# A selective scan's constants loaded one stage earlier, with its first gains and last gates moved to VectorE in quarters

**Profile.** One profiled execution on the slowest core, in us unless ns is written; L12 is line 12 of the kernel. 1 busy time (PEld: TensorE's weight loads), 2 busy tenths in 40 slices (PEclk: granted clock), 3 DMA queues, 4 the chain that ended last, 5 costly groups with the idle time before them and its releaser, 6 DMA issues. The chain is left out here.

```text
span 4411.0 us, 61379 instructions
## 1 busy us (share of the span) xinstructions
PE 3800.8 (86%) x19906; PEld 1928.2 (44%) x19906; DVE 2989.2 (68%) x3917; ACT 2359.5 (53%) x4824; POOL 2261.8 (51%) x2624
## 2 busy tenths in 40 slices
PE   8699999999999999953999999968677777776699
PEld 2333333333333333313988888833233333332266
DVE  5567788788878878823433333347498999999743
ACT  4477777777777777741443333336344444444243
POOL 2434553543322222216777777785576777776400
PEclk8899999999999999976999999979788999998899
DMA  5632232231121122114999999954111111111000
GB/s 184 187 96 74 67 89 57 70 79 47 48 73 52 40 70 57 42 36 138 340 329 327 323 327 323 294 227 167 64 36 38 43 43 43 43 42 42 24 30 24
DMA packets 239648, 511.40 MB, mean 116 GB/s; under 512 B 48525, under 2 KB 118051, under 8 KB 233100
## 3 DMA queue, kind: packets, MB, share of 16 engines
q1 hardware_dynamic: 195676, 422.92, 30.5%
q0 software_dynamic: 39056, 76.24, 5.7%
q10 hardware_dynamic: 4608, 8.39, 0.5%
HBM read 411.17 MB, written 104.60 MB: 117 GB/s over the span
## 5 line engine op out<-in xcount | busy, mean ns | idle before, releaser
L764 DVE TENSOR_REDUCE attn_part_max<-attn_score_q 128x2 f32<-128x1024 f32 (+1 forms) x1152 | 1298.2, 1162 | 307.0 <-PE attn_score_q L1007 204.0
L906 ACT ACTIVATE attn_prob<-attn_score 128x512 f32<-128x512 f32 (+3 forms) x2304 | 1158.6, 566 | 394.2 <-PE attn_score L1045 390.0
L1045 PE MATMUL attn_score<-attn_q_rows,attn_k_rows 99*128 99x512 bf16 (+3 forms) x2304 | 746.3, 365 | 4.1 <-ACT attn_prob L906 4.1
L1924 POOL TENSOR_TENSOR mb_gain<-mb_dtx,mb_b_row 128x2048 f32<-128x2048 f32 x128 | 579.1, 4525 | 285.6 <-DVE mb_h L1970 268.9
L1970 DVE TENSOR_TENSOR_SCAN mb_h<-mb_decay,mb_last,mb_gain 128x512 f32<-128x512 f32 x512 | 617.9, 1266 | 81.9 <-ACT mb_decay L1854 29.6
L1063 PE MATMUL attn_acc<-attn_prob,attn_v_all 128*32 128x512 f32 (+3 forms) x4608 | 623.6, 569 | 4.9 <-DVE attn_part_max L764 4.1
L1854 ACT ACTIVATE mb_decay<-mb_dt,mb_a_col 128x512 f32<-128x512 f32 x512 | 349.8, 686 | 422.4 <-DVE mb_h L1970 419.1
L1782 PE MATMUL mb_ps_y<-mb_ch,mb_ident 128*128 128x512 f32 x1024 | 555.0, 694 | 1.9 <-DVE mb_ch L1978 1.9
L1007 PE MATMUL attn_score_q<-attn_k_rows,attn_q_rows 96*128 96x512 bf16 x1792 | 534.8, 379 | 11.5 <-DVE attn_v_all L755 5.9
L1045 PEld LDWEIGHTS attn_score<-attn_q_rows,attn_k_rows 99*128 99x128 bf16 x2304 | 216.5, 97 | 648.7 <-ACT attn_prob L906 414.8
L1297 PE MATMUL exp_ps_h<-exp_x_k,exp_w_gu 128*128 128x128 f32 x3840 | 483.7, 276 | 0.0
(11 more groups left out here) (274 smaller groups left out, 4930.2 us busy)
## 6 DMA issues: line engine op xcount, KB each, us to landing
exp_w_gu<-in_gate_up SPq DMA_DIRECT2D x320, 512.0 KB
csin_got<-y_rows SPq DMA_DIRECT2D x32, 1024.0 KB
mb_b_row<-b_rows SPq DMA_DIRECT2D x128, 256.0 KB
exp_w_dn<-in_down SPq DMA_DIRECT2D x320, 64.0 KB
num_rows<-attn_acc_sb SPq DMA_DIRECT2D x128, 128.0 KB
attn_half<-num_rows SPq DMA_DIRECT2D x32, 512.0 KB, 6.1
qk_rows<-qkv_part SPq DMA_DIRECT2D x32, 384.0 KB
attn_q_rows<-qk_rows SPq DMA_DIRECT2D x128, 96.0 KB
```

The costliest lines, as they stand in the source:

```text
L764: dve.tensor_reduce(part_max[:, p % PART_RING, 2 * a:2 * a + 2, q:q + 1], score_q[:, item % 2, :, 0:width], AX_X, ALU.max).then_inc(max_ta ...
L906: act.activation(prob[:, s % 2, r, lo:CH], score[:, item % 3, lo:CH], ACT.Exp, scale=DH ** -0.5).then_inc(score_taken, 1)
L1045: pe.matmul(score[:, item % 3, lo:CH], k_rows[0:ROWS + 3, k0:k0 + P], q_rows[0:ROWS + 3, p % Q_RING, lo:CH], start=True, stop=True).then_i ...
L1924: pool.tensor_tensor(gain[:, g % 2], dtx[:, c % 2], b_row[:, g % RING, :].unsqueeze(1).to_broadcast([P, KI, CH]), ALU.mult).then_inc(gain_ ...
```

**Old kernel.**

| | before |
|---|---|
| median of 3 runs | 4406.68 us (4405.6 to 4408.85) |
| the profiled execution's own time | 4412.75 us |
| its span in the trace | 4411.0 us |
| mean granted clock of TensorE | 0.94 of full speed |
| PE busy | 3800.8 us (86%) |
| DVE busy | 2989.2 us (68%) |
| ACT busy | 2359.5 us (53%) |
| POOL busy | 2261.8 us (51%) |

**Reference program.**

```python
xz = einsum('bld,ed->ble', layernorm(x), in_proj_w)
x_p, z = split(xz, 2, axis=-1)                  # 512 channels each
xs = silu_conv(x_p, conv_w, conv_b)
dt = softplus(xs @ dt_w.T + dt_b)               # one rate per channel and token
Bp, Cp = xs @ B_proj_w.T, xs @ C_proj_w.T       # 16 states
A = -exp(A_log)

def step(h, inp):                               # over the tokens
    dt_t, B_t, x_t, C_t = inp
    a = exp(dt_t[..., None] * A)
    b = dt_t[..., None] * B_t[:, None, :] * x_t[..., None]
    h = a * h + b
    return h, einsum('bdn,bn->bd', h, C_t)

y = ys + D_param * xs
y = y * silu(z)
x = x + y @ out_proj_w.T
```

**Patch.** The scan's constants get tiles that live through both stages, and the stage `csin` loads them behind its first six tiles of rows; the ring `got` has 6 tiles instead of 8. ScalarE converts the selection matrix and makes the decay rates in the third chunk of `csin`. In `mb` no engine waits for constants. The first state's rates, inputs and gain are made by VectorE, quarter by quarter, each just ahead of its scan, and ScalarE makes the first two decays between the softplus passes. In the last chunk VectorE also finishes and gates each quarter as soon as its sum in PSUM is complete, the last two gates' inputs are loaded early into a free buffer, and TensorE forms the two output products side by side in two banks.

```diff
-    GOT = 2 * TPC
+    GOT = 6
     with Stage(nc, "csin") as s:
-        ident = s.sb("ident", [P, P])
+        ident = scan["ident"]
+        a_log = s.sb("a_log", [P, KI, NS])
+        sel_f32 = xs_t[0:BC, KI - 1, T - NS * P:].rearrange("p (n m) -> p n m", n=NS)
...
                 for dst, src in ((w_in[:], w["w_in"]), (taps[:], w["taps"]), (bias[:], w["conv_b"])):
                     sp.dma_start(dst, src).then_inc(loaded, 16)
+                for dst, name in ((sel_f32, "sel_c"), (a_log[:], "a_log"), (scan["skip"][:], "skip"), (scan["w_dt"][:], "w_dt"),
+                                  (scan["w_bc"][:], "w_bc"), (scan["bias"][:], "dt_b"), (scan["w_out"][:], "w_out")):
+                    sp.dma_start(dst, w[name]).then_inc(scan_loaded, 16)
...
+                def scan_constants():
+                    act.wait_ge(scan_loaded, 16 * 7)
+                    act.activation(scan["sel"][:], sel_f32, ACT.Copy)
+                    act.activation(scan["a_col"][:], a_log[:], ACT.Exp).then_inc(a_exp, 1)
+                    act.wait_ge(a_exp, 1)
+                    act.activation(scan["a_col"][:], scan["a_col"][:], ACT.Copy, scale=-1.0).then_inc(a_exp, 1)
...
+                    if c == 2:
+                        scan_constants()
                     take_x(c, 2)
...
@@ mamba, SyncE @@
-                for dst, name in ((ident[:], "ident"), (sel_f32, "sel_c"), (a_log[:], "a_log"), (skip[:], "skip"),
-                                  (w_dt[:], "w_dt"), (w_bc[:], "w_bc"), (bias[:], "dt_b"), (w_out[:], "w_out")):
-                    sp.dma_start(dst, w[name]).then_inc(w_loaded, 16)
...
+                    if c == NCH - 1 and m >= 2:
+                        sp.wait_ge(dt_done, NCH * KI)
+                        to = mag[:, m % 2, :]
...
@@ mamba, TensorE @@
-                pe.wait_ge(w_loaded, 16 * 8)
...
-                    mm.then_inc(y_added, 1)
+                        if g == STATES - 1:
+                            mm.then_inc(y_last, 1)
+                    if g < STATES - 1:
+                        mm.then_inc(y_added, 1)
...
-                for m in range(KD):
-                    spare_bank(("out", NCH - 1, m))
+                pe.wait_ge(misc_free, len(order))
+                for k in range(KI):
+                    pe.wait_ge(gated_last, k + 1)
+                    for m, bank in enumerate((misc, ps_c)):
+                        mm = pe.matmul(bank[:], w_out[:, k, m * P:(m + 1) * P], xs_t[:, k, cols(NCH - 1)],
+                                       start=(k == 0), stop=(k == KI - 1))
+                        if k == KI - 1:
+                            mm.then_inc(out_last, 1)
...
@@ mamba, ScalarE @@
                 copy_bc(0)
+                act.wait_ge(zeroed, 1)
                 for m in range(KI):
                     softplus(0, m)
                     softplus_log(0, m)
-                act.wait_ge(a_ready, 1)
-                act.wait_ge(zeroed, 1)
-                decays(0, range(2))
+                    if 1 <= m <= 2:
+                        decays(0, range(m - 1, m))
...
@@ mamba, GpSimd @@
-                for m in range(KI):
-                    rates(0, m)
+                pool.wait_ge(gain_first, KI)
+                pool.nop().then_inc(gain_ready, 1)
                 for g in range(STATES):
                     c, n = divmod(g, NS)
-                    make_gain(g)
+                    if g >= 1:
+                        make_gain(g)
...
-                for m in range(KI):
-                    gate(NCH - 1, m)
...
@@ mamba, VectorE @@
+                def first_gain(m):
+                    d = dt[:, 0, m, :]
+                    dve.wait_ge(log_ready, m + 1)
+                    dve.tensor_tensor(d, d, mag[:, m % 2, :], ALU.add).then_inc(dt_done, 1)
+                    dve.wait_ge(dt_done, m + 1)
+                    dve.tensor_tensor(dtx[:, 0, m, :], d, xs_t[:, m, cols(0)], ALU.mult).then_inc(dtx_ready, 1)
+                    dve.wait_ge(dtx_ready, m + 1)
+                    dve.wait_ge(b_loaded[0], 16)
+                    dve.tensor_tensor(gain[:, 0, m, :], dtx[:, 0, m, :], b_row[:, 0, :], ALU.mult).then_inc(gain_first, 1)
...
                     for m in range(KI):
                         i = g * KI + m
+                        if g == 0:
+                            first_gain(m)
+                            dve.wait_ge(gain_first, m + 1)
                         dve.wait_ge(decay_ready, i + 1)
                         dve.tensor_tensor_scan(h[:, m, :], decay[:, i % 2, :], gain[:, g % 2, m, :],
                                                last[:, n, m:m + 1], ALU.mult, ALU.add).then_inc(h_ready, 1)
...
-                finish(NCH - 1)
-                for m in range(KD):
-                    add_out(NCH - 1, m)
+                c = NCH - 1
+                for m in range(KI):
+                    y_c = xs_t[:, m, cols(c)]
+                    dve.wait_ge(y_last, m + 1)
+                    dve.scalar_tensor_tensor(out=y_c, in0=y_c, scalar=skip[:, m:m + 1], in1=ps_y[:, m, :], op0=ALU.mult,
+                                             op1=ALU.add).then_inc(y_step, 1)
+                    dve.wait_ge(y_step, m + 1)
+                    dve.wait_ge(z_loaded[m % 2], 16 * ((c * KI + m) // 2 + 1))
+                    dve.tensor_tensor(y_c, y_c, z[:, m, :] if m < 2 else mag[:, m % 2, :], ALU.mult).then_inc(gated_last, 1)
+                for m, bank in enumerate((misc, ps_c)):
+                    x_c = x_t[:, m, cols(c)]
+                    dve.wait_ge(out_last, m + 1)
+                    dve.tensor_tensor(x_c, x_c, bank[:], ALU.add)
```

More of the change, by code:

```diff
@@ L47 @@
 EPS = 1e-5
+SCAN_CONSTS = [("ident", [P, P], F32), ("w_dt", [P, KI, DI], F32), ("w_bc", [P, KI, P], F32), ("w_out", [P, KI, D], F32),
+               ("bias", [P, KI], F32), ("skip", [P, KI], F32), ("a_col", [P, KI, NS], F32), ("sel", [BC, NS, P], BF16)]
 def ds(start, size):
@@ L1323, in _, with combine_scan_in @@
                         down(t - 2)
-def combine_scan_in(nc, w, yt_dram, x_t, xs_t, z_dram):
+def combine_scan_in(nc, w, yt_dram, x_t, xs_t, z_dram, scan):
     LEAD = TAPS - 1
     TPC = CH // P
-    GOT = 2 * TPC
+    GOT = 6
     with Stage(nc, "csin") as s:
-        ident = s.sb("ident", [P, P])
+        ident = scan["ident"]
+        a_log = s.sb("a_log", [P, KI, NS])
+        sel_f32 = xs_t[0:BC, KI - 1, T - NS * P:].rearrange("p (n m) -> p n m", n=NS)
         got = s.sb("got", [P, GOT, TOPK, D])
@@ L1354, in combine_scan_in @@
         const_ready = s.sem("const_ready")
+        scan_loaded = s.sem("scan_loaded")
+        a_exp = s.sem("a_exp")
         gathered = [s.sem(f"gathered{v}") for v in range(GOT)]
@@ L1606, in _, with mamba @@
                     convolve(c, 3)
-def mamba(nc, w, xs_t, z_dram, x_t):
+def mamba(nc, w, xs_t, z_dram, x_t, scan):
     RING = 2
@@ L1620, in mamba @@
     with Stage(nc, "mb") as s:
[L1621 to L1629, removed]
+        ident, w_dt, w_bc, w_out, bias, skip, a_col, sel = [scan[name] for name, _, _ in SCAN_CONSTS]
         dt = s.sb("dt", [P, 2, KI, CH])
@@ L1647, in mamba @@
         misc = s.ps("misc", [P, CH])
-        sel_f32 = ch[0:BC].rearrange("p u k t -> p (u k t)")[:, 0:NS * P].rearrange("p (n m) -> p n m", n=NS)
-        w_loaded = s.sem("w_loaded")
-        sel_ready = s.sem("sel_ready")
         zeroed = s.sem("zeroed")
-        a_exp = s.sem("a_exp")
-        a_ready = s.sem("a_ready")
+        gain_first = s.sem("gain_first")
+        y_last = s.sem("y_last")
+        y_step = s.sem("y_step")
+        gated_last = s.sem("gated_last")
+        out_last = s.sem("out_last")
         misc_full = s.sem("misc_full")
@@ L1687, in mamba @@
                 order += [("out", c - 1, m) for m in range(KD)]
-        order += [("out", NCH - 1, m) for m in range(KD)]
         job_number = {job: n for n, job in enumerate(order)}
@@ L1722, in load_z @@
                     i = c * KI + m
-                    if i >= 2:
-                        sp.wait_ge(gated, i - 1)
-                    sp.dma_start(z[:, m % 2, :], z_dram[m, :, cols(c)]).then_inc(z_loaded[m % 2], 16)
+                    to = z[:, m % 2, :]
+                    if c == NCH - 1 and m >= 2:
+                        sp.wait_ge(dt_done, NCH * KI)
+                        to = mag[:, m % 2, :]
+                    elif i >= 2:
+                        sp.wait_ge(gated, min(i - 1, KI * (NCH - 1)))
+                    sp.dma_start(to, z_dram[m, :, cols(c)]).then_inc(z_loaded[m % 2], 16)
                 store_b(0)
@@ L1735, in _ @@
                             load_z(c, 1)
+                        if n == 8 and c == NCH - 1:
+                            load_z(c, 2)
+                            load_z(c, 3)
                         if n in (3, 4) and c >= 1:
                             load_z(c - 1, n - 1)
-                load_z(NCH - 1, 2)
-                load_z(NCH - 1, 3)
             @block.tensor
             def _(pe):
-                pe.wait_ge(w_loaded, 16 * 8)
```

(14 more changed lines are left out.)

**After the run.** The kernel now needs 0.71% less time.

| | before | after |
|---|---|---|
| median | 4406.84 us (4405.6 to 4408.85, 4 runs) | 4377.2 us (4370.19 to 4378.5, 4 runs) |
| ratio after to before | | 0.9929, 95% interval 0.9912 to 0.9946 |
| span of the profiled execution | 4411.0 us | 4368.5 us |
| mean granted clock of TensorE | 0.94 | 0.946 |

The kernel became 29.6 us faster; the interval of the ratio, times 4406.84, is 24 to 39 us. The two profiled executions lie further apart, 42.5 us, so a stage by stage account of them must also show where the other 13 us are.

The account below looks back on a forecast made before the run. Bound by chains that each hold the whole core at three places, not by busy shares: 31 us gained there, less 8 us in the stage of sums, net 23, gives 4383 us, range 4374 to 4393.

Parts of the forecast that it names:

- The wait for the constants: Start of the scan stage: TensorE no longer waits for the last of eight constant loads, 11.8 us less.
- The first state by quarters: Opening of the scan: VectorE works by quarters while softplus runs; first state ends about 7 us earlier, 6 us remain.
- the second state's gain on GpSimd: Opening of the scan: this gain, 4.5 us on GpSimd, then bounds, so 6 of about 7 us remain.
- The end: End of the scan: gating follows the last additions quarter by quarter, both output products interleave; near 4176, 13 us less.
- The price in the stage of sums: Stage of sums: ScalarE's added work and a possible delay from loads and ring, 8 us in all against the gain.
- The 3 us for the added loads and the shorter ring: Stage of sums: added loads and the shorter ring may delay the second chunk's sums by 3 us.
- ScalarE's 5 us in the loop: Stage of sums: a cast, two table loads and small passes, some 5 us where ScalarE idles only 0.94.
- The slower way out: Stage of sums: six tiles make every chunk wait, 4 us in each of eight; near 4413; slower 0.03.

**Why the prediction was right.**

The forecast was 4383 us, 23 us less, in a range of 4374 to 4393; measured were 4377.2 us, 29.6 less. **The main cause of the gain is that three stretches in which one chain of work held the whole core became shorter: 11.8 us of waiting for the constants at the opening of the scan stage went away, 5.8 us went from the first state and 13 us from the end of the last chunk; 4.4 us of that came back in the stage of sums.** That sums to 26.2 us. The old end put back alone left 15.7 of 29.6 us, and the loads alone were worth 7.9, which is 11.8 less about 4.

Point by point:

- **The wait for the constants was forecast at 11.8 us and was 11.80.** The first product started 11.84 us after the stage opened before, and 0.04 after. It was all on the path: TensorE, ScalarE and VectorE each waited for the last load, and GpSimd for what they make. As the prediction allowed, the product itself stayed slow: 6.59 us behind 3.95 us without work, where the same eight passes took 3.60 in the loop of states.
- **The first state by quarters was forecast at 6 us and was 5.8** (5.5 between the traces of before and after). Putting GpSimd's rates and gain and ScalarE's later decays back moved the start of the second state's scan from 32.00 to 37.84 us after the opening. As forecast, the second state's gain on GpSimd takes part of it back: VectorE waits 1.01 us for it. VectorE's quarter pass takes 0.69 us where GpSimd took 1.26, 1.8 times as long. The Trainium skill, GPSIMD Engine Reference, section 4.1 Engine selection, says to make elementwise passes on VectorE because GpSimd is about twice as slow with two inputs; by these rows the trace agrees.
- **The end was forecast at 13 us.** With the old end put back alone that stretch took 25.19 us against 12.21, so 13.0. The trace of before shows 27.86; the further 2.7 us are TensorE's clock, whose mean in this stretch was 0.75 of full speed before, 0.80 with the old end put back and 1.00 after. These 2.7 us lie between two traces of the same old end, so they are chance and not the change's merit.
- **The price in the stage of sums was forecast at 8 us and was 4.4. This term was mis-sized, in both of its parts.** The 3 us for the added loads and the shorter ring were nothing: GpSimd waited 23.0 us for tiles in the stage (6.7 before), at most 9.1 at a time, but TensorE's wait for GpSimd's sums stayed as it was (29.6 us before, 29.5 after), and with the conversions moved ahead of the first chunk, and the same ring and loads, the stage took 208.5 us as before. The other part, ScalarE's 5 us in the loop, cost 6.1, for one chunk took 27.18 us instead of 21.07. Against that, the first chunk took 18.16 us instead of 19.85, and 4.4 is the sum. Those 1.7 us look like luck: TensorE's time for the same 28 products there was 12.50 us instead of 14.19, and in each of the six traces the chunk is 5.7 us longer than that time. With the conversions moved, and the same loads and ring, it took 19.85 again; with the old end or the old first state put back, and the stage of sums as in the kernel after, it took 19.1, and the whole stage 214.0.
- **Why 5 us of ScalarE became 6.1:** each gate product of TensorE needs the one before it emptied by ScalarE. ScalarE came to empty the second gate 12.80 us after the chunk's square, against 8.38 before, which is 4.4 us later; TensorE idled for 3.65 us, and its next product ran at half the speed. The first row is ScalarE before, the second ScalarE after, the others TensorE after:

```profile
2992.00 0.60 ACT L1520 ACTIVATE csin_zb<-csin_ps_z 128x512 f32<-128x512 f32 x1
...
2991.52 0.60 ACT L1532 ACTIVATE csin_zb<-csin_ps_z 128x512 f32<-128x512 f32 x1
...
2986.54 1.98 PE L1464 MATMUL csin_ps_z<-csin_xn,csin_w_in 128*128 128x512 f32 x4 [2.31 <-ACT csin_zb L1532]
2992.17 3.68 PE L1464 MATMUL csin_ps_z<-csin_xn,csin_w_in 128*128 128x512 f32 x4 [3.65 <-ACT csin_zb L1532]
2996.54 1.98 PE L1464 MATMUL csin_ps_z<-csin_xn,csin_w_in 128*128 128x512 f32 x4 [0.69 <-ACT csin_zb L1532]
```

The product behind the idle 2.31 us took 1.98, the one behind 3.65 took 3.68: the 1.7 us more, with the 4.4, are the 6.1. The stretches around it say the same (us, then busy us and instructions of PE, PEld, DVE, ACT and POOL, TensorE's mean granted clock, DMA share, GB/s):

```profile
2992.00:2996.00 4.00, 3.68 (x4) 1.13 (x4) 3.93 (x4) 0.81 (x3) 2.93 (x3) 0.57 0.17 66
2996.00:3002.00 6.00, 5.46 (x19) 2.98 (x20) 2.68 (x7) 3.03 (x6) 0.00 (x0) 1.00 0.50 145
```

A clock of 0.57 in the mean is the 1.2 GHz level for nearly all of these 4 us; the next stretch is at 2.4 GHz.

- **The slower way out, a ring of six that starves every chunk, did not happen.** From the second square on, all chunks but the one with the conversions followed in 20.95 to 21.08 us.

The three local differences of the two traces, -17.3, -15.7 and +4.4, give 28.6 us, close to the 29.6 of the medians. They hold what TensorE's speed gave by chance, 2.7 us at the end and 1.7 in the first chunk of sums. Taken between traces that are alike in this, the pieces are 11.8, 5.8 and 13.0 less 6.1, so the change itself is worth 24.5 us; the remaining 5.1 are within the interval of the ratio, 24 to 39 us, and no run here splits them further. Against the 4403.55 us that the kernel before took in the median of the 18 runs beside the experiments, the gain would be 26.4 us.

The two profiled executions differ by 42.5 us, and 13.9 of that is in stretches whose work did not change. This is not shown to be the change's work. Over the traces of before, after and the four kernels with a part put back or moved, the loop of states took 997.6 to 1011.6 us, and the shortest was the kernel with only the loads moved. The stretches, before and after, with the same columns as above; the pairs are the first chunk of sums, the loop of states and the small experts:

```profile
2921.75:2941.60 19.85, 14.19 (x28) 6.53 (x29) 9.79 (x12) 7.40 (x11) 19.07 (x15) 0.74 0.77 306
2918.54:2936.70 18.16, 12.50 (x28) 5.81 (x29) 9.71 (x12) 7.40 (x11) 17.48 (x13) 0.81 0.96 391
...
3150.52:4162.11 1011.59, 744.55 (x1535) 308.59 (x1534) 929.63 (x677) 433.10 (x752) 704.47 (x252) 0.89 0.13 41
3134.39:4139.44 1005.05, 734.18 (x1534) 303.36 (x1532) 929.56 (x677) 433.20 (x752) 706.82 (x252) 0.90 0.14 42
...
4189.97:4411.00 221.03, 213.22 (x844) 135.95 (x844) 90.11 (x323) 86.38 (x158) 0.24 (x2) 0.97 0.08 27
4151.65:4368.50 216.85, 209.75 (x844) 134.09 (x844) 89.76 (x323) 86.50 (x158) 0.24 (x2) 0.98 0.08 28
```

VectorE, ScalarE and GpSimd took nearly the same time in the loop; TensorE took 10.4 us longer before. Over the six traces its time in the loop for the 1534 or 1535 products in the trace ran from 730.0 to 744.6 us, and the loop's length is in the same order. The stage of small experts took 216.7 to 217.7 us in all five kernels that load the constants early, also in the two with the old end, against 221.0 in the one trace of before; there TensorE took 213.2 us for its 844 products, and 209.5 to 210.1 in the five. So the differences sit in TensorE's time for equal work, at a granted clock of 0.89 against 0.90 in the loop and 0.97 against 0.98 in the last stage. What sets the clock of one execution stays open; a faster end did not set that of the last stage.

**What to carry to other kernels.**

At the first and last step of a pipelined loop look for work that elsewhere hides beside a neighbour: constants that are loaded behind a barrier, a first item made in one piece, a last item drained engine by engine. Here each was paid almost in full, and its price could be read straight from the timeline. Work moved into another stage was free only in a place where its engine was idle: the same conversions cost 6.1 us in the middle of a chunk, and nothing that shows in a gap of 8.19 us ahead of the first one. And when a change is worth some tens of us, compare stretch by stretch: one pair of traces differed by 13.9 us where the work was the same.

**What the runs showed of the hardware that had not been expected.**

- The same eight passes of the last additions, behind the same wait (1.86 and 1.87 us), took 5.40 us in the trace of before and 3.70 in that of after. The wait just ahead does not settle TensorE's level. The Trainium skill, TensorE: Matmul & The Clock Gate, section What's actually happening, says that the count of products that run cold, which is at the lower clock, varies from run to run of one kernel; these traces fit that, but no run here shows the cause.
- A change of ScalarE's function table in the middle of its work cost 1.28 us, as the prediction had priced it, and little more: the load follows the conversion's end by 0.01 us, and the next pass starts 0.02 us behind the load. The Trainium skill, ScalarE: Activation LUTs, section What ACT_TABLE_LOAD costs, states about 1.28 us for the load and 1.38 more for a drain; the rows agree with the load and show no such drain, so for this kernel the measured 1.3 decides.
